# Three one-hot units, sixteen one-hot slots and sixteen paired units in a bilinear interaction kernel

### What does this kernel compute?

```python
e = stack([tbl_f[ids[:, f]] for f in range(40)], axis=1)        # 512 x 40 x 64
z[b, p] = sum((e[b, i] @ W[p]) * e[b, j])                       # 780 pairs p = (i, j)
h = concatenate([z, dense_ctx], axis=1)                         # 512 x 796
h = maximum(h @ W_top1 + b_top1, 0)                             # 512
h = maximum(h @ W_top2 + b_top2, 0)                             # 256
y = h @ W_top3
```

### Which lines change?

One unit fewer is looked up by one-hot products (fields 27 and 28 are gathered instead); one-hot rows have sixteen buffers, eight of them in parts of x that are written later; sixteen units instead of fourteen are taken as pairs, and two groups of quads remain of three; the pace of the gathers is worked out for each gather, with the first 16 gathers free of a wait where it was the first 24.

```diff
-PAIRED = 14
+PAIRED = 16
-GATHERED_FIRST = 3
+GATHERED_FIRST = 16
-HOT_FIELDS = [2, 3, 4, 12, 17, 24, 27, 28]
+HOT_FIELDS = [2, 3, 4, 12, 17, 24]
-HOT_SLOTS = 8
+HOT_SLOTS = 16
...
         parts = 2 * CHUNKS
-        after = [0] * parts * GATHERED_FIRST
-        first = HOT_UNITS + GATHERED_FIRST
-        due = [max(0, self.transposed_at(u) - GATHER_LEAD) for u in range(first, UNITS)]
-        at, u = 0, first
-        while u < UNITS:
-            pace = [(due[v - first] - at) / (v + 1 - u) for v in range(u, UNITS)]
-            step = min(pace)
-            end = u + pace.index(step)
-            for n in range(parts * (end + 1 - u)):
-                after.append(1 + int(at + step * n / parts))
-            at, u = due[end - first], end + 1
+        after = [0] * GATHERED_FIRST
+        at, g = 0, GATHERED_FIRST
+        while g < parts * (UNITS - HOT_UNITS):
+
+            steps = [((max(0, self.transposed_at(u) - GATHER_LEAD) - at) / (parts * (u + 1 - HOT_UNITS) - g), u)
+                     for u in range(HOT_UNITS + g // parts, UNITS)]
+            step, u = min(steps)
+            for n in range(parts * (u + 1 - HOT_UNITS) - g):
+                after.append(1 + int(at + step * n))
+            at, g = max(0, self.transposed_at(u) - GATHER_LEAD), parts * (u + 1 - HOT_UNITS)
...
-        hot = [prod[:, n, :, :] for n in range(HOT_SLOTS)]
+
+        hot = [prod[:, n, :, :] for n in range(HOT_SLOTS // 2)]
+        hot += [x[:, u:u + 2, :] for u in range(HOT_UNITS, HOT_UNITS + HOT_SLOTS, 2)]
```

### What does the profiler show before the change?

The page is one execution under the profiler, slowest core; times in us unless marked ns, Lnnn a source line. Parts: engine busy times, 40 slices in busy tenths (PEclk is TensorE's granted clock), DMA queues, the critical chain, the costliest instruction groups (busy, mean ns, idle before and its releaser), DMA issues.

```text
span 342.0 us, 4138 instructions
## 1 busy us (share of the span) xinstructions
PE 332.7 (97%) x1708; PEld 117.4 (34%) x1708; DVE 255.5 (75%) x233; ACT 36.6 (11%) x59; POOL 210.3 (61%) x168
## 2 busy tenths in 40 slices
PE   2999999999999999999999999999999999999997
PEld 0333333333333333333333334333333333333442
DVE  3985597878878787886888797888889899970000
ACT  0200010000000000102400006000060000000032
POOL 3787776464655647372333877788895899991000
PEclk9999999999999999999999999999999999999999
DMA  6970223131237413131121222212212000000000
GB/s 193 364 260 19 58 58 85 48 84 48 55 82 260 151 47 88 47 80 49 41 74 40 74 67 55 73 44 73 73 33 61 31 2 0 0 2 0 0 0 0
DMA packets 14227, 24.11 MB, mean 70 GB/s; under 512 B 3441, under 2 KB 4337, under 8 KB 14082
## 3 DMA queue, kind: packets, MB, share of 16 engines
q1 hardware_dynamic: 7778, 15.01, 14.2%
q0 software_dynamic: 4096, 4.20, 5.3%
q10 hardware_dynamic: 2336, 4.65, 4.0%
HBM read 23.85 MB, written 0.00 MB: 70 GB/s over the span
## 4 chain that ended last, share of the span: by engine, by line
PE 87%; POOL 8%; DVE 2%; DMA 1%; issue 0%; ACT 0%; ACTq 0%
PE y_ps L472 44%; PE z_ps L493 20%; POOL prod L300 8%; PE y_ps L423 7%; PE y_ps L503 5%; PE t_ps L437 3%; PE y_ps L463 2%; PE y_ps L539 2%; PE t_ps L423 2%; PE t_ps L503 2%; DVE prod L405 1%; DMA lane_rows_sb<-lane_rows 1%; PE y_ps L545 1%; DVE prod L402 0%; DVE prod L400 0%; DVE prod L376 0%
## 5 line engine op out<-in xcount | busy, mean ns | idle before, releaser
L284 POOL DMA_INDIRECT gathered<-in_tbl,ids_sb x128 | 126.1, 985 | 92.3 <-DVE prod L405 60.9
L472 PE MATMUL y_ps<-x,w 64*128 64x512 f32 x768 | 181.0, 605 | 0.3
L405 DVE TENSOR_TENSOR prod<-y_ps,x 128x1024 f32<-128x1024 f32 x96 | 111.3, 1218 | 30.0 <-PE y_ps L472 28.3
L405 DVE TENSOR_TENSOR prod<-y_ps,x_quad 128x1024 f32<-128x1024 f32 x96 | 110.8, 1217 | 10.9 <-PE y_ps L472 9.3
L472 PEld LDWEIGHTS y_ps<-x,w 64*128 64x128 f32 x768 | 68.8, 186 | 102.3 <-issue 75.3
L300 POOL TENSOR_TENSOR prod<-prod 128x1024 f32<-128x1024 f32 x36 | 84.1, 2372 | 6.3 <-DVE prod L405 6.1
L493 PE MATMUL z_ps<-prod,select 128*32 128x512 f32 x640 | 78.8, 600 | 0.2 <-POOL prod L300 0.2
L493 PEld LDWEIGHTS z_ps<-prod,select 128*32 128x32 f32 x640 | 15.8, 108 | 56.1 <-issue 39.8
L423 PE MATMUL y_ps<-prod 128*64 128x512 f32 x96 | 23.2, 647 | 6.5 <-DVE prod L376 6.5
L376 DVE TENSOR_SCALAR prod<-prod,lane_rows_sb 128x1024 f32<-128x1024 int32 x32 | 23.0, 749 | 7.5 <-DMA lane_rows_sb<-lane_rows 5.6
L326 ACT COPY x<-t_ps 128x512 f32<-128x512 f32 x17 | 10.0, 586 | 153.3 <-PE t_ps L437 147.0
(11 more groups left out here) (20 smaller groups left out, 32.9 us busy)
## 6 DMA issues: line engine op xcount, KB each, us to landing
w<-w_rows SPq DMA_DIRECT2D x49, 256.0 KB, 2.8
prod<-hot_ids SPq DMA_DIRECT2D x4, 512.0 KB, 6.4
gathered<-in_tbl,ids_sb POOLq DMA_INDIRECT x128, 2.4
w<-w_rows ACTq DMA_DIRECT2D x1, 1792.0 KB, 8.3
prod<-in_tbl ACTq DMA_DIRECT2D x6, 256.0 KB, 9.4
prod<-in_tbl ACTq DMA_DIRECT2D x4, 128.0 KB, 3.6
w<-w_rows ACTq DMA_DIRECT2D x1, 512.0 KB, 9.7
ids_sb<-ids_rows ACTq DMA_DIRECT2D x1, 80.0 KB, 4.1
```

The costliest lines, as they stand in the source:

```text
L284: nc.gpsimd.indirect_dma_start(gathered[:, slot, c, s * DIM:(s + 1) * DIM], None, tables[f][:, :], bass.IndirectOffsetOnAxis(ap=ids_sb[:, ...
L405: nc.vector.tensor_tensor(prod[:, d % PROD_SLOTS, :, :], y_ps[:, d % DUO_SLOTS, :, :], factor, ALU.mult).then_inc(prod_ready, 1)
L472: last = nc.tensor.matmul(y_ps[:, d % DUO_SLOTS, half, :], w[rows, r % W_SLOTS, d % ROUND, :], x[rows, u, :], start=True, stop=True)
```

### How fast was the old version?

| | |
|---|---|
| time, median of 3 runs | 343.12 us (342.83 to 344.39) |
| profiled execution, its own time | 344.04 us |
| its span in the profile | 342.0 us |
| PE (TensorE) busy | 332.7 us, 97% |
| DVE (VectorE) busy | 255.5 us, 75% |
| POOL (GpSimd) busy | 210.3 us, 61% |
| ACT (ScalarE) busy | 36.6 us, 11% |
| one-hot products, L423, x96 and x32 | 23.2 and 7.0 us busy |
| y products, L472, x768 | 181.0 us busy |
| sums, L493, x640 | 78.8 us busy |
| gathers, L284, x128 | 126.1 us busy |
| additions on GpSimd, L300, x36 | 84.1 us busy |

### What was expected?

The prediction took TensorE, its chain without gaps, to bound the kernel where the change acts. Its terms, -6.3 + 3.1 + 3.4 = +0.2 us, gave a forecast of 343.3 us, range 340.8 to 345.8 us.

### Faster or slower?

The edit hardly moved the run time (+0.27%).

| | before | after |
|---|---|---|
| median | 343.73 us (342.76 to 344.85, 42 runs) | 344.69 us (343.76 to 345.84, 42 runs) |
| ratio | | 1.0027, 95% interval 1.0019 to 1.0034 |
| profiled execution, its own time | 344.04 us | 343.84 us |
| its span | 342.0 us | 341.7 us |
| TensorE busy | 332.7 us | 329.1 us |

The kernel became slower by 0.9 us by the ratio (0.7 to 1.2 us). The two profiled executions stand the other way round, by 0.2 us: the one of after is among its fastest and the one of before is slower than most. So the traces are compared stretch by stretch, and not by their ends.

A forecast was written before the change was run, and what follows sets the result against it.

The forecast's parts named there:

- One one-hot unit gone: TensorE's chain before the rounds: 6.87 us of products go, four transposes of 0.59 us come; later steps 6.3 us earlier.
- TensorE waits for gathers by unit 7: Gathers from the seventeenth wait for the rounds' first product; units 5 to 7 land late, TensorE waits about 3.1 us.
- Four rounds fewer are added on GpSimd: Rounds of four parts: 14 instead of 18 added on GpSimd first; four rounds lose 0.86 us each, 3.4 us.
- the tail: End of the kernel, claimed to stay as it was, like the number of rounds (49).
- no measurable change: Whole kernel: forecast of 343.3 us, +0.2 us; chance 0.58 of lying within 0.5%.
- The other side that was told of: Gathers land later or are gated longer: 2 to 3 us more wait at units 6 and 7, about 346 us.
- the wait does not arise: Case in which TensorE does not wait for the gated gathers by unit 7: about 340.5 us.

### Why the prediction came out right

The main cause of the measured outcome, 344.69 against 343.73 us (ratio 1.0027, 1.0019 to 1.0034), is that two losses of nearly equal size take back the one gain, and a little more. One unit fewer that is looked up by one-hot products takes 6.87 us off TensorE's chain. The gate, the wait of the seventeenth gather for VectorE's first product of the rounds, makes GpSimd idle for 5.4 us and gives 4.0 us of it back, and four rounds fewer that are added on GpSimd give 3.6 us back. With 0.2 us for the new unit's transposes and whatever else the change does after the start of the rounds, the sum is -6.87 + 4.0 + 3.6 + 0.2 = +0.9 us, which is what the medians and the ratio show.

The runs show each part. With 24 gathers free of the gate in place of 16 the kernel took 340.86 us (0.992 of the kernel before); with fourteen units as pairs it took 341.23 us (0.994); with both it took 336.66 us (0.981). With four one-hot units, and the rest as changed, it took 347.94 us (1.012). With eight one-hot buffers in place of sixteen it took 344.77 us, the same as changed. The costs of 4.0 and 3.6 us are taken from the profiles, one of each kernel, from the start of the rounds on.

Point by point, the mechanisms held and two sizes did not:

- **One one-hot unit gone, put at -6.3 us (-6.87 for its products, +0.59 for four transposes).** The 6.87 us are the same in every trace. The transposes were sized too large. The prediction took TensorE's chain to be without gaps, but in the first rounds TensorE also waits for VectorE (before the change eight instructions of the y products took 2.17 us there and 1.92 us later), so a transpose there costs less than it takes. From the start of the rounds to the first transpose that the kernel before had, eight duos later, it took 7.87 us (36.56 to 44.43), and with one unit's transposes more and no late gather 8.00 us (29.57 to 37.57). To unit 7's transposes it took 29.84 us before (36.56 to 66.40) and 29.92 us in that run (29.57 to 59.49). So they cost 0.1 to 0.2 us and not 0.59, and the gain is 6.7 us or a little more; the run with both losses undone gives 6.5 (5.5 to 7.5) by its ratio.
- **TensorE waits for gathers by unit 7, put at +3.1 us.** The mechanism is as told: 24 gathers, 1.25 us apart, from the first product of the rounds, and 2.37 us for the last to land. The trace shows 0.83, 1.35 and 1.54 us of waiting, 3.7 in all, and the cut profiles 4.0 us. The size was off mostly for the same reason as the first term: the sum has TensorE at unit 7 30.4 us after the rounds start (29.69 to 60.1), and without the wait it is there after 29.9, while the gathers, tied to the start of the rounds, come no sooner. They landed 33.75 us after it (28.55 to 62.30), and 33.6 were put. About 0.5 us of this error is the first term's with the other sign.
- **Four rounds fewer are added on GpSimd, put at +3.4 us.** Counted as 14 in place of 18, and measured: 28 additions in place of 36, 3.6 us in the cut profiles. The loss per round is 0.86 us, the sum's 1.85 us against 0.99 us; VectorE, with 4 products of 1.22 us in a round, did not hide it: its products overlap, and in the chain of waits with fourteen units as pairs four of them in a row took 4.63 us, just enough for rounds 4.63 us apart.
- **The sixteen buffers and the tail were left out of the sum.** Rightly: the run with eight buffers is equal, and the chain after the last rounds is the same in both traces (27.92 us of additions against 27.91, then the same products).

The prediction said +0.2 us and the measurement +0.9 us. The 0.7 us between them are the sizes above: -0.4 in the first term, +0.9 in the second, +0.2 in the third. So half of the second error was taken up by the first, and the +0.2 us itself lies outside the interval of the measurement (0.7 to 1.2 us): a change of 0.3% was there, which 42 runs resolve and "no measurable change" did not expect. The forecast of 343.3 us was also 0.6 us low because it stood on the median of three runs, 343.12 us, where 42 gave 343.73.

The other side that was told of, gathers that land still later, did not come: they landed 2.37 us after issue. The time named for a kernel in which the wait does not arise, about 340.5 us, fits the 340.86 us measured with 24 gathers free. What would have made the change fast is also shown. A wait on "the first product of the rounds" costs nothing as long as GpSimd is still busy with ungated gathers when that product ends. Before, 24 gathers went ahead of it and GpSimd reached the gate at 40.04 us, where it idled only the 0.30 us that lie between any two gathers. With 16 it reached it at 25.9 us and idled 5.36 us.

### What carries over to other kernels?

When work in front of a stage is cut, everything that was paced by that stage has to be looked at again: a producer held back until the stage's first result begins the race without a head start, and counted from the opening of the gate, its lateness is (one item fewer than there are x its pace + the landing of the last) less the time until the consumer needs the last. Here that is 23 x 1.25 + 2.37 = 31.1 us, less 27.3 us (from 31.22 us to 58.5, 29.9 after the rounds start), so 3.8 us. A limit that was free (24 items ahead) can become the bottleneck when it is made tighter in the same step. And a change of several parts that comes out near zero should be taken apart: here one constant was hiding 4 us, another 3.6 us, and with both put back the kernel was 1.9% faster than before.

### What did the runs show of the hardware?

**The start of TensorE varies from execution to execution.** These are rows of the timeline of TensorE's weight loads (start us, us, what, the idle time before), of the kernel before:

```profile
10.81 0.26 PEld L423 LDWEIGHTS y_ps<-prod 128*64 128x64 f32 x2 [0.59 <-DVE prod L376]
11.49 0.15 PEld L423 LDWEIGHTS y_ps<-prod 128*64 128x64 f32 x2 [0.41 <-issue]
11.92 0.15 PEld L423 LDWEIGHTS y_ps<-prod 128*64 128x64 f32 x2 [0.28 <-issue]
```

and of the kernel after:

```profile
8.79 0.27 PEld L424 LDWEIGHTS y_ps<-prod 128*64 128x64 f32 x2 [0.58 <-DVE prod L377]
9.49 0.16 PEld L424 LDWEIGHTS y_ps<-prod 128*64 128x64 f32 x2 [0.43 <-issue]
9.92 0.15 PEld L424 LDWEIGHTS y_ps<-prod 128*64 128x64 f32 x2 [0.27 <-issue]
```

Pairs of loads come 0.85 us apart at first and 0.43 us apart later. TensorE had been idle before the first product (6.52 us before, 6.21 us after). The slow stretch lasts 5.0 us in the profile of before and 3.3 us in that of after; it lasts 3.3 us with fourteen pairs and 6.0 us with eight buffers. Each microsecond of it loses half a microsecond, so these profiles differ by up to 1.4 us from this alone. Between the two profiled executions it makes 0.8 us, and the first product came 0.3 us later before the change; together these 1.1 us put the two the other way round than the medians. The granted clock is given as 1.00, the 2.4 GHz level, for the whole stretch, although the pace of the loads is half. The Trainium skill, "TensorE: Matmul & The Clock Gate", section "What's actually happening", says that the count of slow products at the start of a kernel is run-variable; these traces agree, with 3.3 to 6.0 us.

**Gathers are issued more slowly beside VectorE's comparisons.** At about 20 us, while the one-hot rows are made, one gather took 1.02 us with sixteen buffers and 1.41 us with eight; once the comparisons were over, it took 0.94 to 0.95 us in both. The timeline of GpSimd of the kernel after:

```profile
19.69 1.02 POOL L285 DMA_INDIRECT gathered<-in_tbl,ids_sb  x1 [0.30 <-issue]
```

and with eight buffers:

```profile
19.86 1.41 POOL L284 DMA_INDIRECT gathered<-in_tbl,ids_sb  x1 [0.30 <-issue]
```

The Trainium skill, "GPSIMD Engine Reference", section "Specifications", says that GpSimd's interfaces to the on-chip memory are shared with VectorE, with contention beside some kinds of VectorE's instructions. The slower gathers fit that; whether these comparisons are of such a kind no run here shows. What the traces add is when the slowest ones come: while VectorE's comparisons wait for TensorE to free a buffer. With sixteen buffers eight comparisons took 5.38 us and the gathers beside them 1.02 us; in the kernel before, with eight buffers, eight took 6.69 us and the gathers beside them 1.34 to 1.49 us. That this is the cause is not shown. In the kernel after the idle stretch at the gate hides it.
